# A layer of gated scan and feed-forward: two norms on ScalarE, a new order of the feed-forward, and matmuls of the identity at the start

**Trace summary.** One profiled execution on the slowest core, in us unless ns is written; L12 is line 12 of the kernel. 1 busy time (PEld: TensorE's weight loads), 2 busy tenths in 40 slices (PEclk: granted clock), 3 DMA queues, 4 the chain that ended last, 5 costly groups with the idle time before them and its releaser, 6 DMA issues.

```text
span 820.9 us, 13047 instructions; the slowest of 8 cores (812.0 to 820.9 us)
## 1 busy us (share of the span) xinstructions
PE 713.4 (87%) x4192; PEld 321.4 (39%) x4192; DVE 606.1 (74%) x818; ACT 570.3 (69%) x705; POOL 205.1 (25%) x402
## 2 busy tenths in 40 slices
PE   1897899999999998999997598967897979989994
PEld 1443344444444443444443243423343434334441
DVE  5579999989999999959982666837658486583824
ACT  2459686888888787899855496583684947657534
POOL 3102010010202015010031253721716327072504
PEclk9999999999999999999999799989999999999998
DMA  9990728462342725289469439092562906505112
GB/s 191 226 201 1 180 103 187 149 145 87 86 138 86 155 103 131 102 190 168 131 184 235 94 91 268 24 291 46 197 164 59 286 14 231 128 29 127 52 52 103
DMA packets 80179, 111.51 MB, mean 136 GB/s; under 512 B 57840, under 2 KB 57840, under 8 KB 79472
## 3 DMA queue, kind: packets, MB, share of 16 engines
q1 hardware_dynamic: 78240, 98.10, 42.1%
q0 software_dynamic: 1872, 12.58, 9.4%
HBM read 76.06 MB, written 33.55 MB: 134 GB/s over the span
## 4 chain that ended last, share of the span: by engine, by line
PE 26%; DVE 25%; issue 17%; POOL 10%; ACT 9%; DMA 6%; SPq 5%; DVEq 1%; POOLq 0%; ACTq 0%
PE PS L467 13%; PE PS L498 11%; DVE gb L1041 6%; SPq L221 5%; POOL tmp L324 3%; DVE bnst L970 3%; DMA ln1F<-ln 3%; POOL rs L324 3%; POOL tmp L335 3%; ACT junk L621 3%; DVE qt L1053 2%; DVE dq L1011 2%; DVE ln L1074 2%; DVE xc L1080 2%; DVE ln L983 2%
## 5 line engine op out<-in xcount | busy, mean ns | idle before, releaser
L467 PE MATMUL PS<-xc,w_a 128*128 128x512 bf16 x1024 | 236.5, 393 | 38.6 <-DVE ob L1121 21.1
L467 PEld LDWEIGHTS PS<-xc,w_a 128*128 128x128 bf16 x1024 | 102.1, 101 | 171.4 <-issue 61.0
L498 PE MATMUL PS<-w_c,hb 128*128 128x512 bf16 x512 | 115.3, 384 | 1.1 <-DVE hb L1041 0.8
L467 PE MATMUL PS<-xc,w_b 128*128 128x512 bf16 x512 | 112.5, 379 | 3.7 <-ACT r L638 3.7
L621 ACT ACTIVATE junk<-ob 128x1024 bf16<-128x1024 f32 x32 | 33.6, 1050 | 88.1 <-DVE ob L1121 88.1
L1003 DVE TENSOR_TENSOR_SCAN ub<-r,ub,c 128x512 f32<-128x512 bf16 x64 | 82.2, 1284 | 7.2 <-DVE r L997 1.2
L335 POOL TENSOR_SCALAR tmp<-mv 128x2 f32<-128x2 f32 x16 | 11.4, 713 | 257.6 <-DVE mv L973 257.6
L467 PEld LDWEIGHTS PS<-xc,w_b 128*128 128x128 bf16 x512 | 49.8, 98 | 63.6 <-issue 4.6
L498 PEld LDWEIGHTS PS<-w_c,hb 128*128 128x128 bf16 x512 | 49.5, 99 | 64.0 <-issue 8.1
L621 ACT ACTIVATE junk<-qt 128x1024 bf16<-128x1024 f32 x64 | 67.1, 1058 | 8.9 <-DMA qt<-y 8.0
L498 PE MATMUL PS<-fvd,dq 128*128 128x512 bf16 x256 | 66.5, 383 | 5.3 <-ACT qt L694 5.3
(11 more groups left out here) (111 smaller groups left out, 1110.9 us busy)
## 6 DMA issues: line engine op xcount, KB each, us to landing
y<-ob SPq DMA_DIRECT2D x60, 512.0 KB, 3.7
xin<-x SPq DMA_DIRECT2D x44, 512.0 KB, 6.8
qt<-y SPq DMA_DIRECT2D x32, 512.0 KB, 6.3
ub<-x SPq DMA_DIRECT2D x12, 512.0 KB, 7.9
gb<-x SPq DMA_DIRECT2D x8, 512.0 KB, 6.9
w_a<-wr POOLq DMA_DIRECT2D x4, 512.0 KB, 10.4
w_b<-wi POOLq DMA_DIRECT2D x4, 512.0 KB, 20.8
w_c<-ow POOLq DMA_DIRECT2D x1, 2048.0 KB, 21.0
```

What stands on the lines that cost most here:

```text
L467: mm = pe.matmul(bank(m if b is None else b), w[:, (m * KC + k) * 128:(m * KC + k + 1) * 128], act[:, k, :], start=(k == 0), stop=(k == KC ...
L498: mm = pe.matmul(bank(b + half), act[:, k, s * 128:(s + 1) * 128], rhs(k, half * 512), start=(k == 0), stop=(k == KC - 1))
```

**Old kernel.**

| what | before |
|---|---|
| time, median of 3 runs | 821.33 us (820.97 to 821.53) |
| the profiled execution | 823.03 us, span of its slowest core 820.9 us |
| TensorE matmul busy | 713.4 us, 87% |
| VectorE busy | 606.1 us, 74% |
| ScalarE busy | 570.3 us, 69% |
| GpSimd busy | 205.1 us, 25% |
| granted TensorE clock, mean of the slowest core | 0.966 |

**Task.**

```python
# conv: causal, depthwise, 4 taps; d = 1024
def attn(x):
    xc = conv(x) + conv_bias
    r = sigmoid(xc @ Wr.T + br); i = sigmoid(xc @ Wi.T + bi)
    a = sigmoid(log_a) ** (8 * r)
    b = sqrt(clip(1 - a * a, 1e-6, None)) * (i * xc)
    h = scan(a, b)                     # h_t = a_t h_(t-1) + b_t, log of a clipped
    return rmsnorm(h @ out_w.T) * norm_w
def ffn(x):
    xr = mu_r * x + (1 - mu_r) * x_prev  # x_prev: the row before
    xk = mu_k * x + (1 - mu_k) * x_prev
    k = square(relu(xk @ W_k.T))
    return sigmoid(xr @ W_r.T) * (k @ W_v.T)
x = x + layernorm(attn(layernorm(x)))
x = x + layernorm(ffn(layernorm(x)))
```

**Modification.** Two of the four blocks of each chunk from the third on are normalised by ScalarE (`norm1`) and no longer by VectorE; GpSimd makes the bias for it, and the other two blocks are normalised at another place in VectorE's order. `Square` has its scale of 1/32 inside, so that its sum is already a mean, and GpSimd's chains lose a step each. In the feed-forward part the orders of all engines are changed: loads, residuals, norms and transposes of a chunk stand earlier, up to two chunks ahead. TensorE multiplies the identity by a part of `fvd` 28, 8 and 4 times around the transposes of chunk 0.

```diff
+        def by_act(c, s):
+            return c >= 2 and s >= 2
+
+        def wait_ln1(on, c, s):
+            if by_act(c, s):
+                on.wait_ge("ln1a", 2 * (c - 2) + s - 1)
+            else:
+                on.wait_ge("ln1", SUB * c + s + 1 if c < 2 else 2 * SUB + 2 * (c - 2) + s + 1)
...
# sync_program, feed-forward
             for c in range(1, NCH):
-                if c + 2 < NCH:
-                    for s in range(SUB):
-                        load_q(c + 2, s)
-                for s in range(2):
+                for s in range(SUB):
                     store_y(c - 1, s)
                     if c + 2 < NCH:
                         load_X(c + 2, s)
                 if c == 1:
                     for s in range(SUB):
                         transpose_t3(2, s)
-                for s in range(2, SUB):
-                    store_y(c - 1, s)
+                    for s in range(SUB):
+                        load_q(4, s)
+                if c == 2:
+                    for s in range(SUB):
+                        transpose_t3(3, s)
+                if c >= 2:
+                    if c + 3 < NCH:
+                        for s in range(SUB):
+                            load_q(c + 3, s)
                     if c + 2 < NCH:
-                        load_X(c + 2, s)
-                if c >= 2 and c < LAST:
-                    for s in range(SUB):
-                        transpose_t3(c + 1, s)
+                        for s in range(SUB):
+                            transpose_t3(c + 2, s)
...
# gpsimd_program: one of the chains
             def ln3_rstd(c):
                 i, n = SUB * c, SUB * (c + 1)
-                on.wait_ge("x2", SUB * (c + 1))
-                on.wait_ge("sx", SUB * (c + 1))
+                on.wait_ge("x2", n)
                 ts(tmp[:, 0, i:n], sx1[:, i:n], -1.0 / D, 0.0)
                 tt(tmp[:, 1, i:n], tmp[:, 0, i:n], tmp[:, 0, i:n], ALU.mult)
-                ts(tmp[:, 2, i:n], sx2[:, i:n], 1.0 / D, LN_EPS)
-                tt(tmp[:, 3, i:n], tmp[:, 2, i:n], tmp[:, 1, i:n], ALU.subtract)
+                ts(tmp[:, 2, i:n], tmp[:, 1, i:n], -1.0, LN_EPS)
+                on.wait_ge("sx", n)
+                tt(tmp[:, 3, i:n], tmp[:, 2, i:n], sx2[:, i:n], ALU.add)
...
# tensor_program
+            def keep_clock(n):
+                for _ in range(n):
+                    pe.matmul(bank(7), ident[:, :], fvd[:, 0:512], start=True, stop=True)
+
-            on.wait_ge("v_set", 1)
+            on.wait_ge("v_set", 3)
+            keep_clock(28)
             for s in range(SUB):
-                on.wait_ge("ln1", s + 1)
+                wait_ln1(on, 0, s)
                 to_features(ln1, s)
-            on.wait_ge("v_set", 3)
+                if s == 1:
+                    keep_clock(8)
+            keep_clock(4)
...
# scalar_program, attention
+            def norm1(c, s):
+                i = SUB * c + s
+                on.wait_ge("rs1", 2 * c + s // 2 + 1)
+                if c == 2:
+                    on.wait_ge("pt", SUB + s + 1)
+                else:
+                    on.wait_ge("tr1%d" % s, 16 * (c - 2))
+                a.activation(ln1[:, s, :], xin[:, s, :], AF.Identity, bias=nb1[:, i:i + 1],
+                             scale=rs1[:, i:i + 1]).then_inc(S["ln1a"], 1)
...
                 for m in range(KC):
                     sig_r(c, m)
-                if c == 3:
-                    for s in range(SUB):
-                        square_o(0, s)
-                if c == 5:
-                    square_q(0, 0)
-                    square_q(0, 1)
-                if c == LAST - 1:
-                    square_q(0, 2)
-                    square_q(0, 3)
+                if c >= 1 and c < LAST:
+                    norm1(c + 1, 2)
+                    norm1(c + 1, 3)
+                if c in (3, 4):
+                    square_o(0, 2 * (c - 3))
+                    square_o(0, 2 * (c - 3) + 1)
+                if c in (5, 6):
+                    square_q(0, 2 * (c - 5))
+                    square_q(0, 2 * (c - 5) + 1)
...
# scalar_program, feed-forward from chunk 3 on, as it is after (chunks 0 to 2 are written out, reordered too)
+            for c in range(3, NCH):
                 square_v(c - 1, 3)
+                norm4(c - 1, 1)
                 if c + 2 < NCH:
                     square_o(c + 2, 0)
                     square_o(c + 2, 1)
+                relu(c, 0)
+                norm4(c - 1, 2)
                 if c + 2 < NCH:
                     square_o(c + 2, 2)
                     square_o(c + 2, 3)
+                relu(c, 1)
+                norm4(c - 1, 3)
                 if c + 2 < NCH:
                     square_q(c + 2, 0)
                     square_q(c + 2, 1)
+                relu(c, 2)
                 if c + 2 < NCH:
                     square_q(c + 2, 2)
                     square_q(c + 2, 3)
+                relu(c, 3)
+                for s in range(SUB):
+                    sig_f(c, s)
+                if c + 2 < NCH:
+                    square_x2(c + 2, 0)
+                    square_x2(c + 2, 1)
+                    square_x2(c + 2, 2)
+                    square_x2(c + 2, 3)
+                square_v(c, 0)
                 square_v(c, 1)
+                if c + 2 < NCH:
+                    norm3(c + 2, 0)
+                    norm3(c + 2, 1)
+                square_v(c, 2)
                 norm4(c, 0)
-                square_v(c, 2)
+                if c + 2 < NCH:
+                    norm3(c + 2, 2)
+                    norm3(c + 2, 3)
...
# vector_program, attention
                     if c < LAST:
                         ln1_stats(c + 1, 2)
                         ln1_stats(c + 1, 3)
+                        ln1_norm(c + 1, 0)
+                        ln1_norm(c + 1, 1)
                     mul_u(c - 1, 0)
                     mul_u(c - 1, 1)
-                    for m in range(4):
-                        scan_h(c - 1, m)
-                    if c < LAST:
-                        ln1_norm(c + 1, 2)
-                        ln1_norm(c + 1, 3)
-                    for m in range(4, KC):
+                    for m in range(KC):
                         scan_h(c - 1, m)
...
-                if c + 2 < NCH:
-                    ln1_norm(c + 2, 0)
-                    ln1_norm(c + 2, 1)
...
# vector_program, feed-forward from chunk 3 on, as it is after
+            for c in range(3, NCH):
                 evict_v(c - 1, 3)
+                add_y(c - 1, 0)
+                if c > 3 and c < LAST:
+                    shift_diff(c + 1)
                 if c + 2 < NCH:
                     mul_q(c + 2, 0)
                     mul_q(c + 2, 1)
+                add_y(c - 1, 1)
                 if c + 2 < NCH:
                     mul_q(c + 2, 2)
                     mul_q(c + 2, 3)
+                add_y(c - 1, 2)
+                square_k(c, 0)
+                if c == 3:
+                    shift_diff(4)
+                if c < LAST:
+                    mix_k(c + 1)
+                add_y(c - 1, 3)
+                square_k(c, 1)
                 if c < LAST:
                     mix_r(c + 1)
                     halo_f(c + 1)
+                if c + 2 < NCH:
+                    for s in range(SUB):
+                        add_x2(c + 2, s)
+                evict_v(c, 0)
                 evict_v(c, 1)
                 evict_v(c, 2)
```

More of the change, by code:

```diff
@@ L46 @@
     "sx", "n3", "rl", "sgf", "sv", "n4",
-    "bn", "bna", "ln1", "xcv", "cl", "us", "dl", "uc", "t", "mn", "u", "hs", "hc", "q",
+    "bn", "bna", "ln1", "ln1a", "xcv", "cl", "us", "dl", "uc", "t", "mn", "u", "hs", "hc", "q",
     "x2", "dd", "xkm", "xk", "xrm", "xr", "fh", "ka", "v", "y",
@@ L102, in build_nc @@
         nb3 = sb("nb3", [128, NT], F32)
+        nb1 = sb("nb1", [128, NT], F32)
         va = sb("va", [128, NT], F32)
@@ L201, in load_x @@
                 if c >= 1:
-                    on.wait_ge("ln1", SUB * (c - 1) + s + 1)
+                    wait_ln1(on, c - 1, s)
                 sp.dma_start(xin[:, s, :], rows(x_h, c, s)).then_inc(S["lx%d" % s], 16)
@@ L209, in transpose_t1 @@
             def transpose_t1(c, s):
-                on.wait_ge("ln1", SUB * c + s + 1)
+                wait_ln1(on, c, s)
                 on.wait_ge("pc", 4 * c)
@@ L262, in sync_program @@
                     for s in range(SUB):
-                        on.wait_ge("ln1", SUB * LAST + s + 1)
+                        wait_ln1(on, LAST, s)
                         load_X(0, s)
@@ L283, in sync_program @@
             load_q(2, 1)
-            transpose_t3(1, 0)
-            transpose_t3(1, 1)
             store_o(LAST, 3)
+            for s in range(SUB):
+                transpose_t3(1, s)
             load_q(2, 2)
-            transpose_t3(1, 2)
-            transpose_t3(1, 3)
             load_q(2, 3)
+            for s in range(SUB):
+                load_q(3, s)
             for c in range(1, NCH):
-                if c + 2 < NCH:
-                    for s in range(SUB):
```

(178 more changed lines are left out.)

13 lines of the change are left out of this document (2 added, 11 removed).

**Outcome.** Run time went down by 3.8%.

The changed kernel takes 789.66 us (median; 789.17 to 790.55), against 821.15 us of the kernel before beside it. The ratio is 0.9619, with a 95% interval of 0.9603 to 0.9636: 31.5 us less. The profiled execution took 790.55 us, its slowest core spans 789.0 us, and TensorE is busy 716.1 us of it (91%).

What follows compares the result with a forecast made beforehand. TensorE, nearly full in steady attention chunks, was taken to wait for ScalarE's sigmoid, and in the feed-forward for VectorE's eviction and ScalarE's relu. 821 - 8 - 3 - 30 = 780 us, between 763 and 803 us.

Steps and rivals of the forecast that it cites:

- The attention term: Steady attention chunks: two norms moved to ScalarE end VectorE's scans about 1.4 us sooner in each of six chunks, 8 us.
- The start: Before and in chunk 0: identity matmuls raise TensorE's clock, 1.7 us in the gate, about 1.3 in transposes and convolution.
- the feed-forward term: Feed-forward chunks: the new order removes about 30 of 36 us of eviction and relu waits, period near 44 us.
- the strongest way to a slower kernel: Last six chunks: squares and norms before relu and sigmoid lose 8 us each, giving 828 us; slower had chance 0.04.

**Why the prediction came out a little too fast.**

The prediction was 780 us, made of three terms: 8 us in the attention part, 3 us at the start and 30 us in the feed-forward. Measured were 789.66 us, 31.5 us less than before. Where a kernel with a part of the change undone is named below, its gain or loss in us goes by its ratio to the kernel before, which ran beside it on the same chip.

The attention term was right in its mechanism and a little small. ScalarE took two of the four norms of a chunk, the eight scans ran without a break, and TensorE's wait for the input gate fell from 12.7 to 4.0 us. With all four norms back at their old places on VectorE the kernel took 802.27 us and the wait was 12.6 us: the term is 10.2 us, with about 2 us of uncertainty.

The start gave about 2.5 of its 3 us, but hardly by the way that was forecast. The forecast put 1.7 us of it into the first 64 matmuls of the gate, which were to run at the higher clock, and 1.3 us, for which it gave no row, into the transposes and the convolution. On the slowest core these 64 took 14.23 us instead of 15.66, but that is a matter of the core: in the changed kernel five of the eight cores took 14.2 us or less and three took 15.4 us or more, and before the change two cores took 14.0 us. What every core shows lies ahead of them. The transposes of chunk 0 took 1.06 to 1.33 us for each 16 instead of 1.86 us, the convolution 2.01 us instead of 3.3 us or more, and the gate began about 2 us sooner. Without the matmuls of the identity the feed-forward began at 382.4 us in the median of the cores, against 379.9 us, so they are worth about 2.5 us there. The whole time was 0.8 us longer by the ratios, with about 2 us of uncertainty; how much of the 2.5 us stays to the end is open.

The step that failed is the size of the feed-forward term: of 36 us of waits for evictions and relu "about 30" were to go, with a period near 44 us. The part measured 18.2 us less in the traces. Of the 36.0 us, 23.6 us went (evictions from 21.1 to 7.0 us, relu from 14.9 to 5.4 us). But other waits of TensorE grew: that for the mixed input of a chunk from 12.5 to 15.4 us, and that for ScalarE's sigmoid from nothing to 4.6 us. The steady chunks did better than forecast: chunks 4 to 6 take 41.4 to 41.7 us with almost no gap of TensorE. But the forecast took the steady loop for the whole part. The lead of two chunks has to be built up first, and two of the chunks in which this is done became longer: chunk 1 from 47.0 to 53.9 us, chunk 3 from 49.5 to 56.2 us. Chunks 0 to 3 together lost 4.5 us, and all of the part's gain, 22.7 us, lies in chunks 4 to 7. That the sum came out within 10 us is in part luck, as the steady chunks' surplus paid for some of this.

For chunk 1 the cause is shown. In the DMA queue's new order the four transposes of chunk 2 stand behind four stores and four loads. They were ready at 483.4 us, when ScalarE's norms ended, and VectorE got them at 495.9 us, 12.4 us later; before the change it was 5.2 us. With the four loads put behind the transposes, and the same for the next chunk, the kernel took 779.8 us: 11.1 us less (chunk 1 took 48.1 us, and chunk 2 took 43.4 us instead of 50.1), and the wait of 7.38 us ahead of chunk 2 was gone. One page of the Trainium skill states the rule behind it: by "DMA: Bandwidth & Descriptors", section "Queues, rings and completion order", each DMA engine consumes the descriptors of a ring in order. By that rule, a transfer that an engine waits for stands behind what is queued ahead of it; the trace agrees, with 12.4 us behind the loads and 4.2 us ahead of them.

For chunk 3 the likely cause, not shown, is that ScalarE's relu stands behind the squares and norms of chunk 4, which wait for VectorE and GpSimd. The prediction had named this as the strongest way to a slower kernel (squares and norms of a chunk two ahead standing before relu and sigmoid, 8 us in each of six chunks); by the times it came true in one chunk, with 6.7 us. With the evictions of chunk 2 put ahead of the residual of chunk 4 the wait for evictions vanished, the wait for the relu grew to 16.2 us in one piece, and the kernel was 3.2 us slower. So the evictions alone don't set the length of chunk 3; that move also delayed the residual for which the squares wait, and an order with the relu ahead of chunk 4's squares was not tried. The waits also cost more than their own length: chunk 3 takes 14.8 us more than chunk 5, of which 8.6 us are waits of TensorE inside it, and the other 6.2 us are slower matmuls, at a mean granted clock of 0.89 against 1.00 in chunk 5.

A second thing in the feed-forward step was put in the wrong place: the prediction gave the gain to the orders and named GpSimd's chains only "beside it". With the orders alone undone the kernel took 801.25 us, with the chains alone undone 796.76 us: 9.4 us for the orders and 5.6 us for the chains, each on top of the other. From the traces the feed-forward takes 427.9 us before, 418.8 us with the short chains alone, 414.9 us with the orders alone and 409.7 us with both.

So the main cause of the measured gain is the feed-forward's new orders with its shorter GpSimd chains, which let chunks 4 to 6 run almost without a gap of TensorE: 18.2 us of the 31.9 us between the two traces' spans. The other 13.7 us lie ahead of the feed-forward: about 10 us are the norms taken out of VectorE's scans (10.2 us when they alone were put back), and most of the rest is the earlier start. The gain would have been 11.1 us larger with the transposes ahead of the loads.

**What to carry to other kernels.**

A loop that works further ahead has to be costed in its first turns too: there the engines do the work of two chunks in the time of one, and a gain per steady turn must pay for that before it counts. In a DMA queue, put the transfer that an engine will wait for ahead of loads that nobody needs yet. What a change gives at the start of a kernel is better read on all cores than on the slowest one. And before an operation is moved earlier in an in-order engine, see which operation it will stand in front of, and what it waits for itself.

**What the runs showed of the hardware.**

GpSimd's small steps don't have a fixed price. The same step of the last norm's chain (one column, `tmp,vq`), in the changed kernel's GpSimd timeline:

```profile
458.38 2.17 POOL L338 TENSOR_TENSOR tmp<-tmp,vq 128x1 f32<-128x1 f32 x1
...
467.10 0.19 POOL L338 TENSOR_TENSOR tmp<-tmp,vq 128x1 f32<-128x1 f32 x1
```

And VectorE's timeline at the time of the first:

```profile
458.19 2.30 DVE L1159 TENSOR_TENSOR hb<-hb,ln1F 128x4096 bf16<-128x4096 bf16 x1
```

The slow one began inside VectorE's addition of two tensors, 458.19 to 460.49 us, and ended with it; the fast one ran while VectorE waited (466.90 to 472.09 us). It is not a single case: in the feed-forward of this trace nine small steps of GpSimd began inside an operation of VectorE on two tensors (this addition or the difference in L1150, 2.30 us each), and each ended 0.05 to 0.06 us after it; a tenth, a power, ended 0.9 us after it. "GPSIMD Engine Reference" of the Trainium skill, section "8. Key points", says that GpSimd shares its SBUF interfaces with VectorE and contends with some of its instructions, those with two SBUF inputs among them. These rows agree with that; no run here isolates it. It may be a part of why the shorter chains were worth 5.6 us, though a step alone takes 0.19 us; another part may be that fewer steps stand behind the last sum.
